# A gated residual sum done by an accumulating DMA, and new orders of work on five engines

**Profile.** One profiled execution on the slowest core, in us unless ns is written; L12 is line 12 of the kernel. 1 busy time (PEld: TensorE's weight loads), 2 busy tenths in 40 slices (PEclk: granted clock), 3 DMA queues, 4 the chain that ended last, 5 costly groups with the idle time before them and its releaser, 6 DMA issues.

```text
span 521.7 us, 8336 instructions
## 1 busy us (share of the span) xinstructions
PE 467.9 (90%) x2580; PEld 239.7 (46%) x2580; DVE 393.9 (76%) x930; ACT 344.7 (66%) x718; POOL 320.1 (61%) x196
## 2 busy tenths in 40 slices
PE   2874421999999999999999999999999999999996
PEld 1362321444555555555555555544554555454442
DVE  4778997887788777777787777777877777777531
ACT  1567858577777776666666666777676776776641
POOL 6667875365666666666666666565556656666541
PEclk9965565999999999999999999999999999999999
DMA  8990526836555444444544444544544344432342
GB/s 291 409 248 13 114 55 125 180 95 100 130 100 117 107 107 118 110 111 117 121 121 121 121 121 121 121 121 121 121 119 111 107 101 101 127 77 61 94 113 80
DMA packets 97782, 64.47 MB, mean 124 GB/s; under 512 B 86812, under 2 KB 86820, under 8 KB 97764
## 3 DMA queue, kind: packets, MB, share of 16 engines
q1 hardware_dynamic: 96624, 63.98, 49.2%
q10 hardware_dynamic: 1140, 0.28, 0.3%
HBM read 26.50 MB, written 16.78 MB: 83 GB/s over the span
## 4 chain that ended last, share of the span: by engine, by line
PE 86%; DVE 5%; ACT 2%; issue 2%; DMA 2%; POOL 1%; DVEq 0%; SPq 0%; ACTq 0%; POOLq 0%
PE psF L958 64%; PE psM L942 6%; PE psG L913 6%; PE psX L902 6%; PE psF L889 2%; DMA w_rows<-in_L_ffn_weight 1%; ACT xv L618 1%; DVE ec L1089 1%; PE psM L862 1%; PE psM L931 1%; PE psS L923 1%; POOL qb L342 1%; DVE up L1214 0%; DVE w_amax L1051 0%; DVEq L1129 0%
## 5 line engine op out<-in xcount | busy, mean ns | idle before, releaser
L958 PE MATMUL psF<-wt,late 128*128 128x512 f16 x1536 | 339.7, 379 | 0.0
L958 PEld LDWEIGHTS psF<-wt,late 128*128 128x128 f16 x1536 | 150.1, 98 | 172.4 <-issue 2.4
L534 POOL TENSOR_TENSOR xv<-xv,ec 128x1024 f32<-128x1024 f32 x32 | 68.1, 2129 | 151.2 <-DVE ec L1226 151.2
L618 ACT ACTIVATE xv<-xv,up 128x128 f32<-128x128 f32 x256 | 78.0, 388 | 6.6 <-DVE up L1214 6.6
L547 POOL TENSOR_TENSOR late<-late 128x1024 f32<-128x1024 f32 x31 | 73.1, 2359 | 4.8 <-ACT late L714 4.8
L703 ACT ACTIVATE ob<-psF,pow 128x512 bf16<-128x512 f32 x64 | 43.7, 684 | 38.0 <-PE psF L958 38.0
L913 PE MATMUL psG<-xt,fold 128*64 128x128 f32 x512 | 38.5, 298 | 31.7 <-ACT xt L648 31.7
L676 ACT ACTIVATE xv<-late,negm 128x1024 f32<-128x1024 f32 x32 | 36.8, 1149 | 44.9 <-DVE negm L1187 44.9
L540 POOL TENSOR_TENSOR xv<-qb,down 128x1024 f32<-128x1024 bf16 x32 | 61.5, 1921 | 4.3 <-DVE qb L1236 4.3
L1182 DVE SCALAR_TENSOR_TENSOR late<-psM,prob,xs 128x1024 f32<-128x1024 f32 x32 | 41.0, 1282 | 19.6 <-PE psM L942 18.5
L913 PEld LDWEIGHTS psG<-xt,fold 128*64 128x64 f32 x512 | 30.2, 147 | 47.0 <-ACT xt L648 35.7
(11 more groups left out here) (94 smaller groups left out, 487.9 us busy)
## 6 DMA issues: line engine op xcount, KB each, us to landing
xs<-in_x SPq DMA_DIRECT2D x32, 512.0 KB, 4.6
out_x<-late SPq DMA_DIRECT2D x31, 512.0 KB, 5.3
w_rows<-in_L_ffn_weight SPq DMA_DIRECT2D x8, 512.0 KB, 11.8
late<-in_L_xattn_W_q SPq DMA_DIRECT2D x4, 1024.0 KB, 13.2
sets<-in_ctx SPq DMA_DIRECT2D x2, 512.0 KB, 18.0
late<-hi SPq DMA_TRANSPOSE x32, 3.1
late<-lo SPq DMA_TRANSPOSE x32, 5.1
out_x<-late SPq DMA_DIRECT2D x2, 256.0 KB, 2.0
```

The costliest lines, as they stand in the source:

```text
L534: pool.tensor_tensor(xv[:, r, :], xv[:, r, :], ec[:, r, :].bitcast(BF16), ALU.add).then_inc(t_done, 1)
L618: ins = act.activation(dst[:, fs], src[:, fs], ACT.Copy, scale=cols[:, f:f + 1])
L958: mm = pe.matmul(psF[h][:], rows[:, r, k, :], wt[:, w, k, h * HALF:(h + 1) * HALF], start=(part == 0 and k == 0), stop=(part == 2 and k == ...
```

**Starting point.**

| | before |
|---|---|
| measured time, median of 3 (lowest to highest) | 526.01 us (525.71 to 526.09) |
| profiled execution: its own time, and its span | 523.53 us, 521.7 us |
| TensorE matmul busy | 467.9 us (90%) |
| VectorE busy | 393.9 us (76%) |
| ScalarE busy | 344.7 us (66%) |
| GpSimd busy | 320.1 us (61%) |
| GpSimd, the gated sum (31 times) | 73.1 us, 2359 ns each |
| store of a tile, issue to landing | 5.3 us |
| load of a tile of x, issue to landing | 4.6 us |
| transposing DMA of a high part, of a low part | 3.1 us, 5.1 us |

**Computes.**

```python
def reference(x, ctx, itok, g_xattn, g_ffn, router, W_q, b_q, weight):
    x = x + tanh(g_xattn[0]) * attn(layernorm(x))
    x = x + tanh(g_ffn[0]) * ffn(layernorm(x))
    return x

def attn(h):                       # per token, 64 context sets
    scores = ((h @ W_q.T + b_q) @ router.T) / sqrt(1024)
    scores = where(set is in the token's list of four, scores, -inf)
    keep the two largest, softmax over them
    return weights @ ctx           # (64 x 1024) of the sequence

def ffn(h):                        # float8 values, per block of 128
    hd = dequantise(quantise_fp8(h))          # a scale per token and 128 columns
    wd = dequantise(quantise_fp8(weight))     # a scale per 128 x 128 block
    return (hd @ wd.T).astype(bfloat16)
```

**Change tried.** The add on GpSimd is replaced by a DMA issued from GpSimd that adds `gy` onto `x1` in SBUF (`accum_op=ALU.add`). Its completion is counted in a semaphore per `x1` buffer (`summed`), which the store and the next write of the `gy` buffer wait for. GpSimd's slots, a loop over groups of four before, are written out. The orders of the written lists and of the steps in a slot are new on all engines: on TensorE the three parts of half 0 come before those of half 1, on VectorE the rounding steps (`magic`, `rounded`) of a tile move to the slot after, and on GpSimd so does `dequantise`. The lists of ScalarE, TensorE, VectorE and GpSimd for the start are cut here; what is left out permutes the same steps.

```diff
--- before.py
+++ after.py
@@ -275,7 +275,7 @@
         ffn_ready = [sem(f"ffn_ready{h}") for h in range(NH)]
         ob_done = [sem(f"ob_done{h}") for h in range(NH)]
         gy_done = sem("gy_done")
-        fin_done = sem("fin_done")
+        summed = [sem(f"summed{r}") for r in range(R4)]
         last_done = sem("last_done")
         last_stored = [sem(f"last_stored{h}") for h in range(NH)]
 
@@ -299,6 +299,11 @@
                 eng.wait_ge(done[t.place % R2], turns(t.plus(-R2)))
             else:
                 eng.wait_ge(w_done[t.number()], 16 * OB // R2)
+
+        def wait_summed(eng, t):
+
+            if not t.static() or t.number() >= 0:
+                eng.wait_ge(summed[t.place], 16 * (t.group + 1))
 
         def row_of(t):
             return t.group * P
@@ -424,38 +429,38 @@
                         sp.dma_start(out[B - 1, (SB - 1) * P:, h * HALF:(h + 1) * HALF],
                                      x1[:, B - 1, h * HALF:(h + 1) * HALF]).then_inc(last_stored[h], 16)
                 else:
-                    sp.wait_ge(fin_done, count(t))
+                    sp.wait_ge(summed[t.place], 16 * (t.group + 1))
                     sp.dma_start(out[t.place, bass.ds(row_of(t), P), :],
                                  x1[:, t.place, :]).then_inc(out_stored[t.place], 16)
 
 
 
+            turn_w_high(0)
             turn_w_low(0)
-            turn_w_high(0)
+            reload(first(0))
             turn_w_low(1)
             turn_w_high(1)
-            reload(first(0))
+            turn_w_low(2)
             turn_w_high(2)
-            turn_w_low(2)
+            turn_w_low(3)
             turn_w_high(3)
-            turn_w_low(3)
             turn_w_high(4)
             turn_w_high(5)
             turn_w_low(4)
+            reload(first(1))
+            turn_w_high(6)
             turn_w_low(5)
-            turn_w_high(6)
             turn_w_low(6)
+            turn_w_high(7)
             turn_high(first(0))
-            turn_w_high(7)
             turn_w_low(7)
-            reload(first(1))
             turn_low(first(0))
             reload(first(2))
             turn_high(first(1))
             turn_low(first(1))
             turn_high(first(2))
+            store(first(0))
             reload(first(3))
-            store(first(0))
 
             def slot(k, live):
                 if live(-2):
@@ -544,8 +549,7 @@
                 if last_tile(t):
                     return
                 pool.wait_ge(gy_done, count(t))
-                pool.tensor_tensor(x1[:, t.place, :], x1[:, t.place, :], gy[:, t.place % R2, :],
-                                   ALU.add).then_inc(fin_done, 1)
+                pool.dma_start(x1[:, t.place, :], gy[:, t.place % R2, :], accum_op=ALU.add).then_inc(summed[t.place], 16)
 
             pool.memset(ident[:], 0.0).then_inc(ident_cleared, 1)
             pool.memset(ones[:], 1.0).then_inc(consts, 1)
@@ -562,51 +566,50 @@
...
             add_magic(first(0))
+            dequantise(first(0))
             rstd_x1(first(1))
-            dequantise(first(0))
             add_magic(first(1))
-            rstd_x(first(3))
             dequantise(first(1))
             rstd_x1(first(2))
             add_magic(first(2))
+            gated_sum(first(0))
             rstd_x(first(4))
-            dequantise(first(2))
-            gated_sum(first(0))
 
             def slot(k, live):
+                if live(-2):
+                    dequantise(k.plus(-2))
                 if live(-1):
                     rstd_x1(k.plus(-1))
                     add_magic(k.plus(-1))
+                if live(-3):
+                    gated_sum(k.plus(-3))
                 if live(1):
                     rstd_x(k.plus(1))
-                if live(-1):
-                    dequantise(k.plus(-1))
-                if live(-3):
-                    gated_sum(k.plus(-3))
-
-            slots(pool, slot)
+
+            fixed_slots(slot, LOOP0)
 
 
         @block.scalar
@@ -710,7 +713,7 @@
                 r = t.place % R2
                 for h in range(NH):
                     act.wait_ge(ob_done[h], count(t))
-                wait_past(act, fin_done, t.plus(-R2))
+                wait_summed(act, t.plus(-R2))
                 act.activation(gy[:, r, :], ob[:, r, :], ACT.Copy, scale=gates[:, 1:2]).then_inc(gy_done, 1)
 
             def router_cols():
@@ -745,59 +748,59 @@
             act.dma_start(g_raw[:, 1:2], g_ffn.rearrange("(a n) -> a n", a=1)).then_inc(ld_gates, 16)
 
 
-            bias_cols_and_gates()
-            router_cols()
             w_scale_up(0)
             w_scale_up(1)
+            router_cols()
             w_scale_up(2)
+            w_scale_up(3)
+            w_high(0)
+            bias_cols_and_gates()
+            w_dequantise(1)
...
+            high(first(0))
             scale_tile(first(1))
-            high(first(0))
-            x_cols(first(4))
-            mix_cols(first(2))
+            mix_cols(first(3))
             centre(first(2))
             squares(first(2))
             high(first(1))
-            exp_second(first(3))
-            scores_rows(first(4))
             scale_tile(first(2))
-            mix_cols(first(3))
             layer_half(first(0), 0)
             layer_half(first(0), 1)
             gated(first(0))
@@ -808,20 +811,20 @@
                     squares(k.plus(-1))
                 if live(-2):
                     high(k.plus(-2))
-                if live(1):
-                    x_cols(k.plus(1))
                 if live(0):
                     exp_second(k)
                 if live(-1):
                     scale_tile(k.plus(-1))
+                if live(1):
+                    x_cols(k.plus(1))
+                if live(-3):
+                    layer_half(k.plus(-3), 0)
                 if live(0):
                     mix_cols(k)
-                if live(-3):
-                    layer_half(k.plus(-3), 0)
-                    layer_half(k.plus(-3), 1)
                 if live(1):
                     scores_rows(k.plus(1))
                 if live(-3):
+                    layer_half(k.plus(-3), 1)
                     gated(k.plus(-3))
 
             slots(act, slot)
@@ -964,70 +967,71 @@
...
             scores(first(2))
-            turn_choice(first(1))
             turn_scores(first(2))
             turn_x(first(3))
             mix_sets(first(1))
+            turn_x(first(4))
             scores(first(3))
-            turn_x(first(4))
+            turn_scores(first(3))
             scores(first(4))
             turn_choice(first(2))
-            turn_scores(first(3))
+            turn_x(first(5))
             mix_sets(first(2))
+            turn_choice(first(3))
+            mix_sets(first(3))
+            turn_scores(first(4))
             layer(first(0), 0, 0)
+            layer(first(0), 0, 1)
+            layer(first(0), 0, 2)
             layer(first(0), 1, 0)
             layer(first(0), 1, 1)
-            layer(first(0), 0, 1)
-            turn_x(first(5))
-            turn_choice(first(3))
-            layer(first(0), 0, 2)
             layer(first(0), 1, 2)
-            mix_sets(first(3))
             layer(first(1), 0, 0)
-            turn_scores(first(4))
+            layer(first(1), 0, 1)
             layer(first(1), 1, 0)
             layer(first(1), 1, 1)
-            layer(first(1), 0, 1)
             layer(first(1), 0, 2)
+            turn_choice(first(4))
             layer(first(1), 1, 2)
-            turn_choice(first(4))
 
             def slot(k, live):
                 if live(1):
                     scores(k.plus(1))
                 if live(0):
                     mix_sets(k)
-                if live(2):
-                    turn_x(k.plus(2))
+                if live(-2):
+                    layer(k.plus(-2), 0, 0)
                 if live(1):
                     turn_scores(k.plus(1))
                 if live(-2):
-                    layer(k.plus(-2), 0, 0)
+                    layer(k.plus(-2), 0, 1)
+                    layer(k.plus(-2), 0, 2)
                     layer(k.plus(-2), 1, 0)
-                    layer(k.plus(-2), 0, 1)
                     layer(k.plus(-2), 1, 1)
-                    layer(k.plus(-2), 0, 2)
+                if live(2):
+                    turn_x(k.plus(2))
                 if live(1):
                     turn_choice(k.plus(1))
                 if live(-2):
@@ -1255,95 +1259,90 @@
...
+            w_low(7)
+            softmax(first(2))
             tile_scales(first(1))
-            w_low(6)
-            w_low(7)
-            choice(first(2))
+            choice(first(3))
+            add_sets(first(2))
+            low(first(0))
             magic(first(1))
-            softmax(first(2))
-            rounded(first(1))
-            low(first(0))
-            add_sets(first(2))
-            top_two(first(3))
             tile_maxima(first(2))
             variance(first(2))
+            rounded(first(1))
             tile_scales(first(2))
-            choice(first(3))
```

(170 more changed lines are left out.)

**Forecast.** From about 100 us on, TensorE was taken to bound the kernel, so only the start could move the end: 526.0 - 2.3 (TensorE's work into idle time) - 1.2 (VectorE's shorter list) = 522.5 us, range 514 to 536.

**Effect.** The edit saved 1.4% of the run time.

The changed kernel takes 518.61 us (median of 6 runs, 518.00 to 519.56) against 526.05 us for the kernel before (median of 6, 524.64 to 527.99). The ratio is 0.9857, 95% interval 0.9836 to 0.9879: faster by 7.4 us, twice the forecast. The profiled executions took 518.73 us (span 516.9) and 523.53 us (span 521.7), so the pair of traces holds 4.8 us of the gain. Of 19 executions of the kernel before beside the experiments one took 1255.49 us; it is left out of the ratios.

A forecast was written before the change was run, and what follows sets the result against it.

The forecast's parts named there:

- 2.3 us for TensorE's work moved ahead of the first layer: Start: tile 5's x transpose, a choice, a score transpose and a mixing move into TensorE's idle time, about 2.3 us gained.
- 1.2 us for a shorter list on VectorE: Before the slots: fewer VectorE steps may bring first lows earlier, worth 1 to 3 us; the sum took 1.2.
- The sum leaves GpSimd off the path: 0 us.: Steady part: 2.36 us a tile, 73 us in all, leave GpSimd while TensorE's work stays; counted as 0 us.
- The wait for a low half that the new order wants earlier: First layer: low half wanted after 3.5 us in place of 7, set against the gains with no size given.
- The forecast's way to 542 us: Accumulating transfer 2 us later than estimated, SyncE's queue delays low transposes, 0.7 us lost in 28 tiles; slower: chance 0.35.

**Why the prediction was right in its direction and too small.**

**The main cause is the start: the new lists ahead of the slots, on all engines, let the dense layer begin earlier.** With the new slots and the DMA kept and only the lists for the start put back, the kernel took 525.74 us, ratio 0.9974 (0.9948 to 1.0000) to the kernel before, where the whole change has 0.9857. So of the 1.43% some 1.2%, 6 us, are the lists, and all the rest is 0.3%, with an interval of 0 to 0.5%. In the traces the first layer matmul comes at 93.52 us in the kernel before, at 94.74 with the lists put back, and at 89.95 in the changed kernel.

**The forecast.** 522.5 us, 3.5 us faster, made of 2.3 us for TensorE's work moved ahead of the first layer and 1.2 us for a shorter list on VectorE. The measured gain is 7.4 us. The direction and the place, the first 100 us, were right, and the time lay in the range. That is partly luck, as neither term came about in the way that was given for it.

**The step that failed: "VectorE's list is shorter, so the first low parts come earlier: 1.2 us."** The four steps that the new list leaves out (the softmax of tile 3, the statistics of tile 4, two steps of rounding of tile 2) stood at the very end of the old list, behind the low parts of tiles 0 and 1, so leaving them out can't bring those forward. The kernel with the old lists left them out too, and its low part of tile 0 starts at 93.57 us, later than the 92.36 of the kernel before:

```profile
92.36 1.22 DVE L1243 TENSOR_TENSOR lo<-xv,hi 128x1024 f16<-128x1024 f32 x1
```

```profile
93.57 1.22 DVE L1247 TENSOR_TENSOR lo<-xv,hi 128x1024 f16<-128x1024 f32 x1
```

What moves the layer is the order of the steps that stay. It is worth 3.6 us between the traces of the kernel before and the changed one, and some 6 us by the medians with the lists put back, where the sum had 1.2.

**"The sum leaves GpSimd off the path: 0 us."** Right for the kernel as it was: with the DMA alone in the old orders the ratio was 1.0016 (0.9984 to 1.0047). It was not the whole story. In the new orders the sum stands ahead of the `rstd` that the next choice needs, and with an add in that place the kernel took 535.63 us, some 17 us more than with the DMA, with slots of 14.1 us in place of 13.64. By itself the DMA earns nothing; what it does is pay for that place in the order, as its issuing takes 0.89 us of GpSimd where the add took 2.36. Whether the new orders need the sum there at all was not tried: no run has the new lists for the start with an add behind `rstd`, and the gain of the start may well be had without the DMA.

**"2.3 us of TensorE's work moves into idle time."** The work moved and the gain did not come. The wait for a low half that the new order wants earlier, which the forecast put at nothing, did not come either: the first 88 layer matmuls run without a gap. From the first layer matmul to the last, the changed kernel needs 422.92 us, and the kernel with the old lists, where that work still stands behind the first layer block, 422.96 us. By the rows, most of what was saved was given back by the clock. In the changed kernel the granted clock is at half speed, 1.2 GHz, when the layer begins (a row has the stretch in us, then busy time and number of instructions of TensorE, its weight loads, VectorE, ScalarE and GpSimd, the granted clock with 1.00 for full speed, DMA share and GB/s):

```profile
90.00:92.00 2.00, 2.00 (x6) 0.68 (x5) 1.31 (x3) 0.47 (x2) 1.32 (x1) 0.50 0.86 208
92.00:94.00 2.00, 2.00 (x7) 0.77 (x6) 0.58 (x1) 0.00 (x0) 1.34 (x1) 0.64 0.30 121
94.00:96.00 2.00, 2.00 (x11) 0.89 (x10) 0.80 (x5) 1.12 (x2) 1.06 (x2) 1.00 0.00 0
```

It does 6 and 7 matmuls in 2 us, and 11 once the clock is 2.4 GHz: 9 fewer than at full speed, at 0.18 us each some 1.6 us. TensorE had waited 4.10 us for VectorE's sum of tile 2 just before. With the old lists the clock was 0.99 when the layer began, between 94 and 96 us. A wait of 0.44 us for the next copy of x at 113 us takes another part.

**What the new order changes.** The profiles show three things. First, VectorE reaches its low parts sooner. It is busy 24.4 of 25 us between 50 and 75 us before and 23.6 after. Its low parts of the weights were done at 83.6 us (81.97 + 1.65) and not at 87.3 (84.92 + 2.35), and that of tile 0 at 88.0 and not at 93.6:

```profile
81.97 1.65 DVE L1107 TENSOR_TENSOR lo<-w_rows,hi 128x1024 f16<-128x1024 f32 x1
86.82 1.22 DVE L1247 TENSOR_TENSOR lo<-xv,hi 128x1024 f16<-128x1024 f32 x1
```

Second, its short operations were held up less by GpSimd in that stretch. The three scales of tile 0 and the reciprocal between them, in VectorE's timeline of the kernel before and of the changed one:

```profile
68.77 2.08 DVE L1208 TENSOR_SCALAR amax<-acmax,rstd 128x8 f32<-128x8 f32 x1
70.89 0.20 DVE L1211 RECIPROCAL ainv<-amax 128x8 f32<-128x8 f32 x1
71.01 1.70 DVE L1212 TENSOR_SCALAR down<-amax 128x8 f32<-128x8 f32 x1
72.62 2.16 DVE L1214 TENSOR_SCALAR up<-ainv,rstd 128x8 f32<-128x8 f32 x1
```

```profile
67.43 0.87 DVE L1212 TENSOR_SCALAR amax<-acmax,rstd 128x8 f32<-128x8 f32 x1
68.33 0.20 DVE L1215 RECIPROCAL ainv<-amax 128x8 f32<-128x8 f32 x1
68.45 2.05 DVE L1216 TENSOR_SCALAR down<-amax 128x8 f32<-128x8 f32 x1
70.42 0.23 DVE L1218 TENSOR_SCALAR up<-ainv,rstd 128x8 f32<-128x8 f32 x1
```

The four take 6.0 us before (68.77 to 74.78) and 3.2 us after (67.43 to 70.65); in a slot they take 0.7 us (312.06 to 312.79). Two of those of before, the 2.08 and the 2.16 us, lie on the chain that ended last in that kernel. Taking each operation of 50 to 75 us against the shortest of its kind, VectorE was held up for 10.3 us before, 10.3 us with the old lists in the new kernel, and 6.4 us after. Over the first 94 us the difference is smaller, 16.5 us before and 14.5 after, as the new order is held up more in the first 25. Third, ScalarE and TensorE: the router scores of tile 4 no longer stand between the last wait and the layer. Before, TensorE waited 16.7 us for that copy of x, which ScalarE began only at 88.35 us, and needed 4.2 us from its end (89.35) to the layer; after, it needs 3.3 us from the end of the sum of tile 2 (86.70) to the layer. Which of these carries how much was not tried: a run with only that copy moved, and one in which GpSimd waits until the scales are made, would tell. That the lists together make the gain is shown; the split is argued from the traces.

**The slot, not counted.** With the slots and the DMA changed and the old lists, a slot lasts 13.64 us and not 13.68: 1.0 us in 24 slots. Moved alone into the kernel before, TensorE's order within a slot made it slower, 616.71 us, since ScalarE's exponential then waits 4.66 us behind a copy.

**The part that the two profiles don't show.** Spans differ by 4.8 us, medians by 7.4. The kernel before has two levels: of 18 runs on the experiments' chip four took 523.6 to 525.1 us and fourteen 526.7 to 528.5. (In the comparison that gave the result its six runs spread from 524.6 to 528.0 with no such gap.) Its profile, 523.53 us, is of the lower level. The changed kernel stayed within 518.0 to 519.6. The spread seems to go with the old lists for the start. With the DMA alone, which keeps them, ten runs lie between 524.5 and 529.4 us, and with only the lists put back ten lie between 523.5 and 527.2. The kernel with the new lists and the add stays within 535.4 to 536.8 in four. A trace of the upper level exists for the kernel with the DMA alone, which has the same lists (528.18 us). It is up to 0.8 us behind in the first 36 us and 0.1 us at 38; then one operation differs, shown first in the kernel before and then in that one, each with GpSimd's operation beside it:

```profile
40.25 0.23 DVE L1060 TENSOR_SCALAR blk_diag<-ident,blk_amax 32x32 f32<-32x32 f32 x1
...
40.35 2.14 POOL L342 TENSOR_TENSOR qb<-w_rows,ec 128x1024 bf16<-128x1024 f32 x1
```

```profile
40.46 2.13 POOL L347 TENSOR_TENSOR qb<-w_rows,ec 128x1024 bf16<-128x1024 f32 x1
40.53 2.08 DVE L1064 TENSOR_SCALAR blk_diag<-ident,blk_amax 32x32 f32<-32x32 f32 x1
```

In the first VectorE starts 0.10 us ahead of GpSimd and takes 0.23 us; in the second it starts 0.07 us behind and takes 2.08 us, to within 0.02 us of GpSimd's end. From there every step up to 73 us is 2.15 us later, and the layer begins at 96.3 us and not at 93.5, the rest being a slower clock just before. The new lists make the block maxima early, at 34.8 us, and the same operation takes 0.82 us at 35.25. That this collision is also what separates the two levels of the kernel before is inferred from the like size (2.15 us, and 2 to 4 us between the levels); no trace of its own upper level is at hand. If it is, most of the missing 2.6 us is the new lists' too, and belongs to the start like the rest.

The Trainium skill, page "SBUF — State Buffer", section "Who interferes with whom", says that VectorE and GpSimd share a port pair, that VectorE's `tensor_scalar` can enter modes which use it, and that whoever issues first then has the pair for the whole instruction while the other is blocked. The trace agrees for this `tensor_scalar`: 0.17 us of order decide between 0.23 and 2.08 us, and it ends with GpSimd's operation; which mode it ran in no trace shows.

**The danger that did not come.** The forecast's way to 542 us was a transfer that lands late and holds up SyncE's queue. It lands 4.6 us after its issue, below the 5 to 7 that were estimated: at about 312.2 us for an issue at 307.61. The store goes out at 314.32 behind the other transfers of the queue, and with its 5.2 us the buffer is free at about 319.5 for a write at 320.02: 0.5 us to spare where there were 1.6. In two tiles VectorE did wait for the store, 2.42 and 1.74 us at 156.68 and 170.00 us, and TensorE has no gap there. The transposes of the low half take 5.6 us from issue to landing in place of 5.1. That is the new orders and not the transfer: with the add put back they take 5.7 us, and with the DMA alone in the old orders 5.2. The wait for the store that was feared came with the add in the new orders, 45.7 us in 25 tiles.

**What to carry to other kernels.**

When the steady part runs with one engine full, look for gains in the start, and there at the engine that is busy in it. Leaving a step out of a list helps only what stands behind it. Short operations that take 2 us beside a long one of GpSimd may be time to be won by order alone. Work moved off an engine that is not the limit can be worth nothing and still be worth 17 us once an order is chosen that needs its place free; test such a change with the orders and without. An order of steps on one engine is not to be moved alone when the queues of its suppliers keep theirs: the same slot of TensorE gained 1 us with the others and lost 17% without them.

**What was not expected of the hardware.**

- A `tensor_scalar` of VectorE on 128x8 takes 0.12 to 0.23 us alone. Beside an operation of GpSimd on 128x1024 five took 1.7 to 2.2 us and one 0.87 in the two profiles before and after, and each ended 0.03 us after GpSimd's. For one on 32x32, a shift of 0.17 us against GpSimd's made the difference between 0.23 and 2.08 us, and the steps behind it, up to 73 us, came 2.15 us later.
- With TensorE's order alone moved, it waits 2.1 us in each of 26 slots with the clock at 1.00. In 18 of them the clock then falls to 0.50 and eight matmuls take 2.7 to 3.6 us; in the other 8 it stays and they take 1.89. A short gap in each slot can cost more than its length.
- The accumulating transfer of 512 KB within SBUF lands in 4.6 us (4.5 to 5.3 over 31 of them), about as fast as the plain load (4.5 us) and store (5.2 us).
- The Trainium skill, page "DMA: Bandwidth & Descriptors", section "Anatomy of one DMA — SWDGE (gpsimd) path", fits a transfer by 2.0 us and the bytes over 436 GB/s. For 512 KB that gives an estimate of 3.2 us; the measured 4.6 us, in a kernel whose DMA engines are two thirds busy, is what counts here.
